# Two attention stages: the upper head half's rows of batches 1 to 3 are loaded from GpSimd's queue

## The edit

For batches 1 to 3, in both layers, SyncE issues only the lower half's loads (`par` 0); GpSimd issues the upper half's (`par` 1) at the same steps of its own program, after the same waits. The lower half counts on `loaded`, the upper half on `rows_in`, which the constant rows also use; before the first maxima product of each part TensorE waits for both. Batch 0 stays in the sync queue. The bytes moved are the same.

```diff
+        def rows_in_place(eng, dst, scr, b, part, par):
+            g0, g1 = groups(b, part)
+            rows = slice(par * HALF_P, par * HALF_P + QK_ROWS)
+            cols = slice((par * HG * PAIR + PAIR * g0) * T, (par * HG * PAIR + PAIR * g1) * T)
+            done = (rows_in if par else loaded)[part] if b else (first_loaded, *loaded)[part]
+            eng.dma_start(dst[rows, b % 2, g0:g1].rearrange("r g p t -> r (g p t)").bitcast(F32),
+                          scr[b].rearrange("r (d h) t -> (r d) (h t)", d=HD)[:, cols]).then_inc(done, 16)
+        def load_keys(eng, b, part, halves=range(2)):
+            for par in halves:
+                rows_in_place(eng, ka, k_scr, b, part, par)
+        def load(eng, b, part, halves=range(2)):
...
+                    if layer == 0:
+                        eng.wait_ge(k_stored, 48 * b)
+                    for j in range(2):
+                        eng.wait_ge(q_stored[j], 48 * b)
+                if b == 1:
+                    eng.wait_ge(mx_full, 8 + 1)
+                elif b >= 2:
+                    eng.wait_ge(st_full, 8 * NG * (b - 1))
+            elif b:
+                eng.wait_ge(mx_full, 8 * (NG * (b - 1) + groups(b, part)[0]) + 1)
+            if layer == 1 and b:
+                load_keys(eng, b, part, halves)
+            for par in halves:
+                rows_in_place(eng, qa, q_scr, b, part, par)
+                if layer == 0:
+                    rows_in_place(eng, ka, k_scr, b, part, par)
...
                             if t == 16 * b - 15 + 4 * part:
-                                load(b, part)
+                                load(sp, b, part, (0,))
...
                         constant_rows(2)
+                    for b in range(1, B):
+                        for part in range(2):
+                            if t == 16 * b - 15 + 4 * part:
+                                load(pool, b, part, (1,))
...
-                                pe.wait_ge(loaded[part if b else part - 1], 64 * (b + 1))
-                            if s in row_pieces:
+                                pe.wait_ge(loaded[part if b else part - 1], 64 + 32 * b)
+                                if b:
+                                    pe.wait_ge(rows_in[part], 32 * n_kinds * (2 - part) + 32 * b)
+                            if s in row_pieces[:2]:
                                 piece = row_pieces.index(s)
-                                pe.wait_ge(rows_in[piece % 2], 32 * n_kinds * (piece // 2 + 1))
+                                pe.wait_ge(rows_in[piece], 32 * n_kinds)
```

More of the change, by code:

```diff
@@ L425, in store_queries @@
                 eng.dma_start(q_scr[b, r, :, 2 * j * P:2 * (j + 1) * P].rearrange(channels, p=P), qst[:, j, part].bitcast(F32)).then_inc(q_stored[j] if b else q_first, 16)
+        def rows_in_place(eng, dst, scr, b, part, par):
[9 more added lines that the diff above has]
+        def load(eng, b, part, halves=range(2)):
+            if part == 0:
+                if b == 0:
+                    if layer == 0:
+                        eng.wait_ge(k_first, 48)
+                    eng.wait_ge(q_first, 96)
+                else:
+                    if layer == 0:
[12 more added lines that the diff above has]
+                rows_in_place(eng, qa, q_scr, b, part, par)
+                if layer == 0:
+                    rows_in_place(eng, ka, k_scr, b, part, par)
         def keys_free(eng, b):
@@ L487, in load_y @@
                     sp.dma_start(y, dram["ys"][T * b:T * (b + 1)].rearrange("(j p) d -> p j d", p=P)).then_inc(x_in[b], 16)
[L489 to L530, removed]
                 def load_max(s):
@@ L555, in _ @@
                     load_y(1)
-                    load_keys(0, 0)
-                    load_keys(0, 1)
+                    load_keys(sp, 0, 0)
+                    load_keys(sp, 0, 1)
                     load_y(2)
                     load_y(3)
-                    load_keys(0, 2)
+                    load_keys(sp, 0, 2)
                 if layer == 0:
@@ L567, in _ @@
                 for part in range(3):
-                    load(0, part)
+                    load(sp, 0, part)
                 for t in steps:
```

## The program it belongs to

```python
# layer 0: q = layernorm(x), k = v = ctx, 16 heads of 16 channels
q = q * cos + rotate_half(q) * sin
k = k * cos + rotate_half(k) * sin
scores = jnp.einsum('bqhd,bkhd->bhqk', q, k) * scale + bias[None]
attn = jax.nn.softmax(scores, axis=-1)
out = jnp.einsum('bhqk,bkhd->bqhd', attn, v)
...
# layer 1: projections, no rotation and no bias
qh, kh, vh = (proj(q, Wq, bq), proj(k, Wk, bk), proj(v, Wv, bv))
scores = jnp.einsum('bhqd,bhkd->bhqk', qh, kh) / jnp.sqrt(jnp.float32(D_K))
attn = jax.nn.softmax(scores, axis=-1)
x = jnp.einsum('bhqk,bhkd->bhqd', attn, vh)
```

## Where the time went without the edit

| | before |
|---|---|
| time, median of 3 runs | 984.21 us |
| the profiled execution's own time | 987.49 us |
| its span | 985.6 us |
| TensorE busy | 901.1 us (91%) |
| VectorE busy | 638.0 us (65%) |
| ScalarE busy | 561.0 us (57%) |
| GpSimd busy | 342.1 us (35%) |
| DMA share of GpSimd's queue (q0) / sync queue (q1) | 11.0% / 46.4% |

### One profiled run, no edit

One profiled execution on the slowest core, in us unless ns is written; L12 is line 12 of the kernel. 1 busy time (PEld: TensorE's weight loads), 2 busy tenths in 40 slices (PEclk: granted clock), 3 DMA queues, 4 the chain that ended last, 5 costly groups with the idle time before them and its releaser, 6 DMA issues. The chain is left out here.

```text
span 985.6 us, 17772 instructions
## 1 busy us (share of the span) xinstructions
PE 901.1 (91%) x6868; PEld 618.2 (63%) x6868; DVE 638.0 (65%) x1105; ACT 561.0 (57%) x837; POOL 342.1 (35%) x351
## 2 busy tenths in 40 slices
PE   4179999999898999999879999999999799999997
PEld 3033434444657999999753444444445699999997
DVE  6588888999450111111486778888869579866685
ACT  2138887778333323323324777676747477777883
POOL 7698674000001223222240422011002437767541
PEclk9559999999889999999985999999989999999999
DMA  6779391600559999998673518352002457878875
GB/s 240 185 230 214 108 212 57 111 3 24 176 180 398 386 334 347 339 340 288 157 200 69 134 35 163 89 104 53 3 24 88 140 171 214 224 227 247 273 208 149
DMA packets 57224, 176.05 MB, mean 179 GB/s; under 512 B 8480, under 2 KB 30368, under 8 KB 44416
## 3 DMA queue, kind: packets, MB, share of 16 engines
q1 hardware_dynamic: 40928, 139.26, 46.4%
q0 software_dynamic: 13008, 29.37, 11.0%
q10 hardware_dynamic: 3216, 6.43, 1.7%
HBM read 133.48 MB, written 40.50 MB: 177 GB/s over the span
## 5 line engine op out<-in xcount | busy, mean ns | idle before, releaser
L1125 DVE TENSOR_REDUCE a_row_max<-ps_ring 128x2 f32<-128x1024 f32 x256 | 308.4, 1222 | 67.3 <-PE ps_ring L834 66.0
L994 ACT ACTIVATE a_probs<-ps_ring 128x1024 f32<-128x1024 f32 x256 | 260.8, 1023 | 100.3 <-PE ps_ring L849 97.9
L868 PE MATMUL ps_out<-a_probs,a_vaug 128*32 128x256 f32 x2048 | 167.6, 400 | 2.1 <-ACT a_out_sb L1000 1.4
L834 PE MATMUL ps_ring<-a_ka,a_qa 52*128 52x512 f32 (+1 forms) x512 | 122.8, 482 | 35.2 <-DMA a_ka<-scratch_k_scr 22.3
L849 PE MATMUL ps_ring<-a_qa,a_ka 56*128 56x512 f32 (+1 forms) x512 | 132.0, 512 | 3.6 <-DVE a_row_max L1125 3.2
L1427 ACT ACTIVATE e_hid<-ps_ring,e_wts 128x128 f32<-128x128 f32 x184 | 52.1, 370 | 116.3 <-PE ps_ring L1515 66.3
L849 PEld LDWEIGHTS ps_ring<-a_qa,a_ka 56*128 56x128 f32 (+1 forms) x512 | 49.2, 188 | 94.9 <-issue 66.4
L834 PEld LDWEIGHTS ps_ring<-a_ka,a_qa 52*128 52x128 f32 (+1 forms) x512 | 52.8, 204 | 68.5 <-ACT a_probs L994 22.9
L868 PEld LDWEIGHTS ps_out<-a_probs,a_vaug 128*32 128x32 f32 x2048 | 41.0, 109 | 80.5 <-issue 76.2
L1515 PEld LDWEIGHTS ps_ring<-e_xst,e_wts 128*128 128x128 f32 x736 | 87.3, 195 | 2.0 <-issue 0.8
L1515 PE MATMUL ps_ring<-e_xst,e_wts 128*128 128x128 f32 x736 | 87.6, 278 | 0.6 <-DVE e_xst L1596 0.6
(11 more groups left out here) (316 smaller groups left out, 1423.5 us busy)
## 6 DMA issues: line engine op xcount, KB each, us to landing
a_probs<-in_w SPq DMA_DIRECT2D x32, 1024.0 KB, 5.5
e_wts<-in_w SPq DMA_DIRECT2D x23, 1156.0 KB, 8.5
e_wts<-in_w SPq DMA_DIRECT2D x23, 1024.0 KB, 7.9
a_qa<-scratch_q_scr SPq DMA_DIRECT2D x28, 384.0 KB, 8.8
a_ka<-scratch_k_scr SPq DMA_DIRECT2D x28, 384.0 KB, 6.9
scratch_q_scr<-a_qst POOLq DMA_DIRECT2D x36, 256.0 KB, 3.3
scratch_k_scr<-a_kst POOLq DMA_DIRECT2D x9, 512.0 KB, 13.1
scratch_q_scr<-a_qst SPq DMA_DIRECT2D x12, 256.0 KB, 3.2
```

The lines of the kernel that those rows point to most:

```text
L834: ins = pe.matmul(to[:, par], qa[rows, b % 2, g, p, qt * P:(qt + 1) * P], ka[rows, b % 2, g, p], start=True, stop=True)
L868: ins = pe.matmul(m.ps_out[VW * h:VW * (h + 1), cols], vaug[:, b % NV, kc, HG * g + h], probs[:, t % 3, h, cols], start=(kc == 0 and half ...
L994: nc.scalar.activation(probs[:, t % 3, 2 * half:2 * half + 2], unit("s", n), ACT.Exp, scale=HD ** -0.5).then_inc(exp_done, 1)
L1125: dve.tensor_reduce(row_max[:, s % 3, qt, :, p], unit("m", n), AX.X, ALU.max).then_inc(mx_read, 1)
```

## Forecast, written ahead of the run

TensorE was taken to set the pace where the change acts; 0 gained and 0 to 0.5 us lost by a few more TensorE waits gave 984.4 us, unchanged, range 981.8 to 987.8 us.

## Timing with the edit

The edit cost 1.1% of the run time.

The changed kernel takes 997.56 us (median of 6 runs, 988.85 to 1000.24) against 984.4 us of the kernel before beside it (6 runs, 981.12 to 987.15): 1.0107 times, 95% interval 1.0079 to 1.0136. It is slower, by 1.1% by this ratio and by 1.3% by the two medians. Executions of one kernel spread by about 1%, so a trace, which shows one of them, can't give the size of a change; the ratios do.

What follows compares the result with a forecast made beforehand.

Steps and rivals of the forecast that it cites:

- No load of batches 1 to 3 is late, so there is nothing to gain.: Both attentions: TensorE waits for no load of batches 1 to 3, so halving SyncE's issues gains 0 us.
- GpSimd stands 3.4 us for its stores and spends 1.5 us on issues.: First attention, batch 1: GpSimd waits 3.4 us, then makes two issues at about 0.73 us, 4.9 us in all.
- Later idle times absorb the delay, and none of it lies on the path that sets the end.: First attention: next query block 3.7 us later, absorbed by idle times of 3.46, then 3.5 to 6 us; end unaffected.
- In the second attention GpSimd is 0 to 40% busy, so none of it lies on the path.: Second attention: GpSimd, 0 to 40% busy, takes the added loads without moving the end; 0 to 0.5 us lost overall.
- The strongest way to slower is rows that land late behind GpSimd's queue.: First attention: late upper rows cost TensorE 6.4 us, giving 990.6 us; slower by over 0.3% had chance 0.22.

## Review

### Why the prediction was wrong

The forecast was 984.4 us, unchanged, within 981.8 to 987.8 us; measured were 997.56 us.

The main cause: the waits that the change puts into GpSimd's program delay tensor operations of GpSimd, which then run while VectorE wants to negate the row maxima (a product with -1 on 16 elements per partition); that small operation was held up until they paused. It lasted 3.16 us near 76 us and 1.07 us near 643 us, where its median is 0.18 us; TensorE had nothing to do for a moment and then worked at half its clock, for about 3 and 14 us. With the negation written as reductions, which no GpSimd operation held up (0.19 us at most), the changed kernel took 0.9994 of the time before, where it takes 1.0107 as it stands; the kernel before gained less by the same rewriting (0.9960). With GpSimd issuing the loads at nine of the twelve places, but none of its tensor work moved, the time was 1.0011 of that before.

- *No load of batches 1 to 3 is late, so there is nothing to gain.* This held: no wait for these rows stands in TensorE's list, before or after.
- *GpSimd stands 3.4 us for its stores and spends 1.5 us on issues.* Nearly: 4.35 us and 1.06 us, so the next work came 5.4 us after the last store, not 4.9. What ended the 4.35 us in this execution was a maxima product of TensorE, for which the loads also wait, and not the landing of the stores. (One issue was put at 0.73 us; the mean of the three stores' 2.26 us is 0.75, and a load's issue took 0.53.)
- *Later idle times absorb the delay, and none of it lies on the path that sets the end.* This is the step that failed. GpSimd did catch up, and its stores were in time. But only those who wait for GpSimd's results had been looked for. At the two places VectorE waited for no result of GpSimd; it was held up because the two were at work at the same time.
- *In the second attention GpSimd is 0 to 40% busy, so none of it lies on the path.* A busy share was taken for the argument. The load of batch 3 waits 43.24 us for scores of batch 1, and the add of the output bias behind it moved from about 595 to 641 us. It took no longer than before, but fell on a negation, and the stretch around it grew from 25.0 to 31.2 us, more than the first attention's 3.4 us.
- *The strongest way to slower is rows that land late behind GpSimd's queue.* The side was named with the wrong mechanism: with GpSimd's waits and two idle transfers in place of its loads, and all rows in the sync queue, the kernel still took 1.0049 of the time before (interval 1.0014 to 1.0084), and no wait of TensorE for these rows was seen.

The page "SBUF — State Buffer" of the Trainium skill, section "Who interferes with whom", states that GpSimd shares one pair of ports to the SBUF with VectorE, that a product with a constant can take that pair and is then blocked while GpSimd has it, and that a reduction never contends on this chip. The trace agrees: 3.16 us and 1.07 us for the product, 0.17 and 0.19 us for the reductions in its place.

Not settled is the size of the clock's part. The same 1.1 us negation was followed by 14 us of half clock in two traces of the changed kernel and by 3.4 us with the waits alone, which may be why that kernel lost only half. Whether rows in flight at that moment lengthen the fall, or chance does, was not separated; nor is a remainder of some 0.3% told from nothing. Nor can one fall in one trace be put down to a held negation by itself. With the bias adds moved ahead of the loads, a negation of 2.33 us near 78 us cost no clock. And in the last stretch of the second attention half clock lasted about 17 us in two traces that have no long negation there: the kernel before with reductions, and the kernel whose GpSimd work was left unmoved.

### What to carry to other kernels

Before work goes to an engine that is not the bottleneck, list what stands behind the new waits in its program, and ask when that will run now and beside what, not only who needs its result. A wait put ahead of independent work moves that work: place it behind, or issue from an engine whose queue holds only transfers, and look where the work falls then (with the bias adds put ahead of the loads, the collision near 643 us was gone and a new one stood at 516 us). Keep small operations that feed TensorE in a form that doesn't need the neighbour engine to be still.

### What the runs showed of the hardware

A small VectorE operation can be held over several GpSimd operations: the negation lasted 3.16 us over three that follow each other without a semaphore (L484, L485, L486), and 4.00 and 4.34 us in two other executions, each ending in the first gap of GpSimd's. It is not always so. In the kernel before, a negation at 65.34 us was done after 0.45 us, at 65.79, when one GpSimd operation had ended (65.75) and the next had begun without a gap (65.71). What tells the two cases apart, no run here shows.

A short starvation of TensorE can cost more than itself: in the second attention TensorE's two waits behind the long negation were 0.65 and 1.01 us (one of 0.83 us in the kernel before), and the stretch lost 6.2 us, with about 14 us at a granted clock of 0.50. It need not: with the bias adds moved, waits of 0.80 and 0.45 us near 80 us left the clock at 1.00. A wait of 0.83 us near 684 us was followed by about 17 us of half clock where the GpSimd work was left unmoved, and one of 0.83 us near 687 us in the kernel before by none until 719 us.
